# Routed experts on chosen tokens only, through DRAM blocks by index, in a scan, attention and experts kernel

### What does this kernel compute?

```python
H, E, I, TOPK, SHI = 256, 16, 176, 4, 352
logits = x2 @ gate_w.T
probs = softmax(logits)
top_w, top_i = top_k(probs, TOPK)
top_w = top_w / sum(top_w)
wfull = sum(one_hot(top_i, E) * top_w[..., None], axis=1)
gu = einsum('th,eih->tei', x2, w1)
g, u = gu[..., :I], gu[..., I:]
down = einsum('tei,ehi->teh', silu(g) * u, w2)
routed = einsum('te,teh->th', wfull, down)
sg, su = split(x2 @ sh_gu_w.T)
shared = (silu(sg) * su) @ sh_down_w.T
x = layernorm(x + hid + routed + shared)
```

### Which lines change?

The shared experts stay as they were (three tiles). For the routed ones the ranks of the chosen tokens in each expert are summed by matmul, each expert's tokens get slots in blocks of 128, and 32 indirect DMAs scatter the rows (256 values, 16 slots, 16 weights, the token's number) to DRAM. 47 blocks are then loaded one by one; a block's expert is read into a register of TensorE, which addresses the weights of all 16 experts in SBUF. Results are added by index into three DRAM arrays in turn, which are read back and added to `hid` ahead of the layernorm. The fill of the DRAM arrays is issued by ScalarE ahead of the attention.

```diff
+BLOCKS = (T * TOPK + NE * (P - 1)) // P
+ROW = D + 2 * NE + 1
+ACCS = 3
+X_BUFS, X_SEMS, Y_BUFS = 8, 4, 3
...
     def scalar(act):
+        act.wait_ge(keep["blank_made"], 2)
+        act.dma_start(keep["xs"].rearrange("(b p) f -> p b f", p=P),
+                      space.blank.rearrange("p (a f) -> p a f", a=1).to_broadcast([P, BLOCKS, ROW])
+                      ).then_inc(keep["filled"], 16)
+        for zeros in keep["acc"]:
+            act.dma_start(zeros.rearrange("(b p) f -> p b f", p=P),
+                          space.blank[:, 0:D].rearrange("p (a f) -> p a f", a=1).to_broadcast([P, ACC_ROWS // P, D])
+                          ).then_inc(keep["filled"], 16)
...
     def sync(sp):
+        def load_block(b):
+            if b < TOPK:
+                sp.wait_ge(sent[TOPK - 1 - b], 16 * TT)
+            if b >= X_BUFS:
+                sp.wait_ge(xt_ready, X0 + b - X_BUFS + 1)
+                sp.wait_ge(w_picked, b - X_BUFS + 1)
+                last = b - X_BUFS
+                sp.wait_ge(added[last % ACCS], 16 * (last // ACCS + 1))
+            if b >= X_SEMS:
+                block_loaded(sp, b - X_SEMS)
+            sp.dma_start(xg[:, b % X_BUFS, :], xs[b * P:(b + 1) * P, :]).then_inc(ld_x[b % X_SEMS], 16)
...
+        for i in range(0, TT, 2):
+            for k in range(ACCS):
+                sp.dma_start(space.accb[:, k, i:i + 2, :],
+                             acc[k][i * P:(i + 2) * P, :].rearrange("(i p) f -> p i f", p=P)).then_inc(ld_e[i // 2], 16)
...
     def gpsimd(pool):
+        for j in reversed(range(TOPK)):
+            for i in range(TT):
+                nc.gpsimd.indirect_dma_start(out=xs, out_offset=bass.IndirectOffsetOnAxis(
+                    ap=space.idx[:, i, j:j + 1], axis=0), in_=xrow[:, i, :], in_offset=None).then_inc(sent[j], 16)
+        def add_block(b):
+            k = b % ACCS
+            pool.wait_ge(y_done, Y0 + b + 1)
+            if b >= ACCS:
+                pool.wait_ge(added[k], 16 * (b // ACCS))
+            token = xg[:, b % X_BUFS, AT_TOKEN:AT_TOKEN + 1].bitcast(mybir.dt.int32)
+            nc.gpsimd.indirect_dma_start(out=acc[k],
+                                         out_offset=bass.IndirectOffsetOnAxis(ap=token, axis=0),
+                                         in_=y[:, b % Y_BUFS, :], in_offset=None, compute_op=ALU.add
+                                         ).then_inc(added[k], 16)
...
     def tensor(pe):
+        def of_expert(b, first, count):
+            return moe[:, bass.ds(experts[b], 1), first:first + count].rearrange("p a n -> p (a n)")
...
+        def gate_up_block(b):
...
+            pe.wait_ge(xl_done, X0 + b + 1)
+            if b >= 2:
+                pe.wait_ge(am_done, G0 + b - 1)
+            for c in range(DC):
+                passes = ((0, 0), (0, EW), (1, 0))
+                for q, (part, low) in enumerate(passes):
+                    mm = nc.tensor.matmul(ps[:, b % 2, 0:2 * EI], xt[part][:, b % 2, c * P:(c + 1) * P],
+                                          of_expert(b, low + c * 2 * EI, 2 * EI), start=(c + q == 0),
+                                          stop=(c + q == 3), skip_group_check=True)
+            mm.then_inc(gu_ready, 1)
...
+        for b in range(BLOCKS):
+            gate_up_block(b)
+            if b:
+                down_block(b - 1)
+            if b + 2 < BLOCKS:
+                turn_block(b + 2)
+            turn_act(b)
+        down_block(BLOCKS - 1)
...
     def scalar(act):
+        for b in range(BLOCKS):
+            silu_block(b)
+            if b:
+                take_block(b - 1)
+            if b + 2 < BLOCKS:
+                high_block(b + 2)
+            high_act(b)
+            if EARLY + b < NE:
+                high_expert(EARLY + b)
+        take_block(BLOCKS - 1)
...
     def vector(dve):
+        for b in range(BLOCKS):
+            act_block(b)
+            if b + 2 < BLOCKS:
+                pick_weight(b + 2)
+                low_block(b + 2)
+            low_act(b)
+            for e in late:
+                if e - EARLY == b:
+                    low_expert(e)
+        def last_adds(i):
+            dve.wait_ge(ld_e[i // 2], LD0 + 16 * (NE // TT + ACCS))
+            for k in range(ACCS):
+                if k:
+                    dve.wait_ge(acc_summed, LD0 + ACCS * i + k)
+                nc.vector.tensor_tensor(hid[:, i, :], hid[:, i, :], space.accb[:, k, i, :], ALU.add
+                                        ).then_inc(acc_summed, 1)
```

More of the change, by code:

```diff
@@ L68, with by_vector, loaded_c @@
 SCALE_AFTER = (58, 58, 60, 60)
+def by_vector(n):
+    return n % NS % 3 == 1 or n % NS == NS - 1
+def loaded_c(k):
+    return 16 * len(range(k, sum(not by_vector(n) for n in range(UNITS)), C_BUFS))
 class Space:
@@ L125, in __init__ @@
-        self.rest = keep["rest"]
-        self.fifth = keep["raw"][:, GM - 1, :]
+            self.top, self.mx = sb("top", [P, TT, 8]), sb("mx", [P, TT, 8])
+            self.gt, self.slots = sb("gt", [P, TT, NE], F32R), sb("slots", [P, TT, NE])
+            self.over = sb("over", [P, NE, TT])
+            self.eb_int = sb("ebi", [P, BLOCKS], mybir.dt.int32)
+            self.eb_f = sb("ebf", [P, BLOCKS])
+            self.nblk, self.ends, self.starts = (sb(n, [P, NE]) for n in ("nblk", "ends", "starts"))
@@ new lines, in __init__ @@
+            self.token_of = self.xrow[:, :, AT_TOKEN:AT_TOKEN + 1].bitcast(mybir.dt.int32)
+        with ExitStack() as ctx:
+            self.moe = ctx.enter_context(nc.sbuf_tensor("e_moe", [P, NE, 2 * EW], F32R))
+        with ExitStack() as ctx:
+            self.moe_raw = [ctx.enter_context(nc.sbuf_tensor(f"e_raw{e}", [P, 2 * EW], F32)) for e in range(NE)]
+        with ExitStack() as ctx:
+            self.accb = ctx.enter_context(nc.sbuf_tensor("e_accb", [P, ACCS, TT, D], F32))
+        with ExitStack() as ctx:
+            ctx.enter_context(nc.sbuf_tensor("e_gap2", [P, 39248], F32))
+            self.y = ctx.enter_context(nc.sbuf_tensor("e_y", [P, Y_BUFS, D], F32))
@@ new lines, in expert_raw, with rest_of_expert, pool_below, last_added @@
+    def expert_raw(e):
+        return space.moe_raw[e][:, EW:2 * EW]
+    def rest_of_expert(vector_engine, e, done):
+        return vector_engine.tensor_tensor(moe[:, e, EW:2 * EW], expert_raw(e), moe[:, e, 0:EW].bitcast(F32),
+                                           ALU.subtract).then_inc(done, 1)
+    def pool_below(e):
+        return sum(x in BY_POOL for x in range(e))
+    RANKS = ps[:, 5, 0:TT * NE].rearrange("p (t e) -> p t e", e=NE)
+    TOTALS = ps[:, 5, TT * NE:(TT + 1) * NE]
+    def last_added(k):
+        return 16 * len(range(k, BLOCKS, ACCS))
@@ new lines, in block_loaded, with load_expert @@
+    def block_loaded(engine, b):
+        engine.wait_ge(ld_x[b % X_SEMS], X_SENT + 16 * (b // X_SEMS + 1))
+    def sync(sp):
+        def load_expert(e):
+            sp.dma_start(expert_raw(e), d["moe_w"][e]).then_inc(ld_e[e % TT], 16)
+        def load_block(b):
[9 more added lines that the diff above has]
+            sp.dma_start(xg[:, b % X_BUFS, :], xs[b * P:(b + 1) * P, :]).then_inc(ld_x[b % X_SEMS], 16)
+        summed(sp, TT - 1)
+        for e in range(EARLY):
+            load_expert(e)
+        sp.wait_ge(w_done, SH_TILES)
+        sp.wait_ge(d_done, SH_TILES)
+        sp.wait_ge(routed, 2)
+        load_block(0)
+        sp.wait_ge(eh_done, EARLY)
+        sp.wait_ge(dn_ready, TT)
+        load_expert(8)
+        load_expert(9)
+        load_expert(10)
+        load_block(1)
+        load_expert(11)
+        load_expert(12)
+        load_block(2)
+        load_expert(13)
+        load_expert(14)
+        load_block(3)
+        load_expert(15)
+        for b in range(4, BLOCKS):
+            load_block(b)
+        for k in range(ACCS):
+            sp.wait_ge(added[k], last_added(k))
+        for i in range(0, TT, 2):
+            for k in range(ACCS):
+                sp.dma_start(space.accb[:, k, i:i + 2, :],
+                             acc[k][i * P:(i + 2) * P, :].rearrange("(i p) f -> p i f", p=P)).then_inc(ld_e[i // 2], 16)
@@ L1729, in gpsimd, with rest, low_expert @@
         nc.gpsimd.tensor_tensor(gate[1][:], gate_raw[:], gate[0][:].bitcast(F32), ALU.subtract).then_inc(gl_done, 1)
-        def rest(j, k, cols, high, low):
-            pool.wait_ge(high, j + 1)
+        def rest(k, cols, high, low):
+            pool.wait_ge(high, k + 1)
             nc.gpsimd.tensor_tensor(w[1][:, k, cols], raw[:, k, cols], w[0][:, k, cols].bitcast(F32),
                                     ALU.subtract).then_inc(low, 1)
-        for k in range(3):
-            rest(k, k, slice(0, 2 * D), wh_done, w_done)
+        def low_expert(e):
+            pool.wait_ge(eh_done, e + 1)
+            rest_of_expert(nc.gpsimd, e, el_pool)
@@ L1745, in gpsimd @@
[L1745 to L1751, removed]
+        for k in range(SH_TILES):
+            rest(k, slice(2 * D, 3 * D), dh_done, d_done)
+        low_expert(0)
+        pool.wait_ge(tokens_made, 1)
@@ L1800, in gate_up, with rank @@
```

(257 more changed lines are left out.)

399 lines of the change are left out of this document (168 added, 231 removed).

### Where does the old version spend its time?

The page is one execution under the profiler, slowest core; times in us unless marked ns, Lnnn a source line. Parts: engine busy times, 40 slices in busy tenths (PEclk is TensorE's granted clock), DMA queues, the critical chain, the costliest instruction groups (busy, mean ns, idle before and its releaser), DMA issues.

```text
span 770.4 us, 12306 instructions
## 1 busy us (share of the span) xinstructions
PE 733.2 (95%) x4036; PEld 572.4 (74%) x4036; DVE 568.5 (74%) x1222; ACT 458.4 (60%) x1022; POOL 343.4 (45%) x305
## 2 busy tenths in 40 slices
PE   7996899999989999999999999998999999999996
PEld 3443455455546888898889989987879888888986
DVE  3689999998899678847884876677665655647376
ACT  4699869777765467727763675475753433425153
POOL 1006989999779733513432443132334222313130
PEclk9998999999999999999999999999999999999999
DMA  8022433433221200000010110000318551515101
GB/s 326 17 76 80 111 111 96 127 102 108 68 88 57 81 29 29 29 28 29 29 56 0 45 37 28 22 22 27 117 32 226 143 159 48 162 50 169 48 0 55
DMA packets 25212, 59.02 MB, mean 77 GB/s; under 512 B 3616, under 2 KB 5152, under 8 KB 25040
## 3 DMA queue, kind: packets, MB, share of 16 engines
q1 hardware_dynamic: 25024, 58.21, 25.0%
q10 hardware_dynamic: 144, 0.26, 0.1%
HBM read 57.21 MB, written 1.25 MB: 76 GB/s over the span
## 4 chain that ended last, share of the span: by engine, by line
PE 52%; issue 18%; DVE 13%; POOL 11%; ACT 5%; DMA 0%; DVEq 0%; POOLq 0%; SPq 0%; ACTq 0%
PE ps L1036 11%; PE ps L1038 10%; PE ps L1037 10%; PE ps L551 8%; POOL a_p L1163 4%; POOL m_ring L408 3%; PE ps L500 3%; DVE m_ring L905 3%; POOL a_wl L1157 3%; PE ps L456 2%; PE ps L509 2%; PE ps L1226 2%; PE ps L555 2%; DVE e_aw L2080 1%; DVE e_sg L2072 1%
## 5 line engine op out<-in xcount | busy, mean ns | idle before, releaser
L1163 POOL TENSOR_TENSOR a_p<-a_p,a_rs 128x128 f32<-128x128 f32 x124 | 58.9, 507 | 166.4 <-DVE a_rs L1494 166.4
L551 PE MATMUL ps<-m_ring,ident 128*128 128x512 f32 x256 | 120.5, 598 | 5.5 <-POOL m_ring L408 5.4
L1733 POOL TENSOR_TENSOR e_wl<-raw,e_wh 128x512 fp32r<-128x512 f32 (+1 forms) x55 | 57.4, 1053 | 150.8 <-ACT e_wh L1873 78.2
L408 POOL TENSOR_TENSOR m_ring<-m_ring,m_c_sb 128x1024 f32<-128x1024 f32 x40 | 94.3, 2365 | 15.2 <-DVE m_ring L905 13.8
L400 POOL TENSOR_TENSOR m_ring<-m_du,m_b_sb 128x1024 f32<-128x1024 f32 x31 | 73.4, 2366 | 59.9 <-DVE m_ring L892 59.9
L551 PEld LDWEIGHTS ps<-m_ring,ident 128*128 128x128 f32 x256 | 46.8, 190 | 49.7 <-issue 37.0
L1383 ACT ACTIVATE a_p<-a_p,a_nmax 128x128 f32<-128x128 f32 (+1 forms) x128 | 57.0, 447 | 37.4 <-DVE a_nmax L1487 37.1
L1036 PE MATMUL ps<-a_rowsh,e_wh 128*128 128x512 f32 x200 | 78.2, 391 | 0.0
L1037 PE MATMUL ps<-a_rowsl,e_wh 128*128 128x512 f32 x200 | 77.9, 389 | 0.0
L1038 PE MATMUL ps<-a_rowsh,e_wl 128*128 128x512 f32 x200 | 77.9, 389 | 0.0
L905 DVE TENSOR_TENSOR_SCAN m_ring<-m_first,ps 128x1024 f32<-128x1024 f32 x32 | 72.8, 2276 | 6.6 <-ACT ps L754 4.4
(11 more groups left out here) (233 smaller groups left out, 2118.1 us busy)
## 6 DMA issues: line engine op xcount, KB each, us to landing
raw<-in_expert_w SPq DMA_DIRECT2D x30, 384.0 KB, 3.4
raw<-in_attn_w SPq DMA_DIRECT2D x20, 512.0 KB, 3.3
m_c_sb<-bc SPq DMA_DIRECT2D x40, 256.0 KB, 3.5
m_b_sb<-bc SPq DMA_DIRECT2D x32, 256.0 KB, 4.1
e_wb<-wt SPq DMA_DIRECT2D x18, 256.0 KB, 4.6
e_wb<-wt SPq DMA_DIRECT2D x4, 448.0 KB, 5.7
e_wb<-wt SPq DMA_DIRECT2D x4, 384.0 KB, 4.3
x<-in_x_tok SPq DMA_DIRECT2D x1, 1024.0 KB, 9.5
```

Of the source, the lines that this page charges most:

```text
L408: nc.gpsimd.tensor_tensor(split(slot(n)), split(slot(n)), c_sb[:, k % C_BUFS:k % C_BUFS + 1, :].to_broadcast([P, 2, HALF]), ALU.mult).then ...
L551: nc.tensor.matmul(ps[:, Y_BANK + c, :], ident[:, :], slot(n)[:, c * HALF:(c + 1) * HALF], start=False, stop=False, skip_group_check=True) ...
L1163: nc.gpsimd.tensor_tensor(p[:, b, cols], p[:, b, cols], rs[:, b, t:t + 1].to_broadcast([P, count]), ALU.mult).then_inc(norm_done, 1)
L1733: nc.gpsimd.tensor_tensor(w[1][:, k, cols], raw[:, k, cols], w[0][:, k, cols].bitcast(F32), ALU.subtract).then_inc(low, 1)
```

### What were the times without the change?

| what | before |
|---|---|
| median of 3 runs | 773.25 us (772.03 to 774.5) |
| profiled execution, span | 770.4 us |
| TensorE busy | 733.2 us, 95% |
| VectorE, ScalarE, GpSimd busy | 568.5, 458.4, 343.4 us |
| DMA | 59.02 MB, mean 77 GB/s |
| chain that ended last | TensorE 52%, issue 18%, VectorE 13%, GpSimd 11%, ScalarE 5% |

### Faster or slower?

New time over old: 1.0786, so slower.

The kernel after took 834.25 us (833.07 to 836.63) beside 773.01 us of the kernel before: ratio 1.0786, 95% interval 1.0751 to 1.0821, so slower by 61 us. The prediction said 764 us in 728 to 808.

A forecast was written before the change was run, and what follows sets the result against it. It took TensorE to bound the expert tiles the change removes; shared experts and routing to near 597 us, fourth block near 618, 43 blocks to near 740, then 25 us summed to 765 us; predicted 764 us, range 728 to 808.

The forecast's parts named there:

- the sum: Whole kernel: shared experts and routing end near 597 us, then block loop, final adds and layernorm, giving 765 us.
- the first scatter: Ahead of the routed experts: row scatters run one by one on GpSimd from about 577 us.
- the fourth block: Start of the routed experts: this block's rows arrive near 618 us, after the 32 scatters.
- the 43 blocks behind it: Routed experts after the early blocks: 2.75 to 2.9 us each, ending near 740 us.
- the tail: Behind the last block: last indirect add and reload about 8 us, then 24 adds and the layernorm, 25 us together.
- what bounds the kernel before: Expert tiles of the old kernel: TensorE bounds a group of five, busy 41.77 us of 42.
- The pace of a block: Routed-expert loop over three engines: about 2.7 us for each block, with waits 2.9 us.
- four steps of ScalarE and three of VectorE in a row: Within a block, done in order: ScalarE steps about 0.35 to 0.4 us each, VectorE steps near 0.4 us each.
- TensorE's work alone: Within a block: twelve matmuls and four transposes estimated at 2.1 us, 99 us for 47 blocks.
- the start of the blocks: From scattering at about 577 us to block four near 618 us, priced from GpSimd's 1.05 us and a 4.6 us landing.
- The slower way that it named: Routed experts: a scatter holds GpSimd 2 us or a block takes 3.3 us, then 790 us; slower overall had chance 0.41.
- the routed tiles before: Old kernel's routed experts: four groups of five tiles and part of the first, about 180 us, which the change removes.

### Why was the prediction wrong?

**The main cause, and the step that failed: a piece of the change that the sum left out.** The prediction added up the experts only, and took over from the kernel before the time at which they can begin: it put the first of the 32 indirect DMAs that scatter the rows (scatters) at 577 us. It started at 610.65 us. The change also fills 10.5 MB of DRAM, and ScalarE issues these four DMAs in its own stream ahead of the attention; the sum put that at nothing. ScalarE stood still for 35.7 us there and TensorE, waiting for its results, did 11.86 us of work in 45. With the same fills issued by SyncE the kernel took 799.86 us, 34.4 us less than the 834.25 us, at the same DMA traffic. That is more than half of the 61 us by which it became slower, and half of the 70 us by which the prediction missed. Of it, about 24 us are the issue of the second to fourth fill behind the first, and about 11 us the wait for the row of blank values that the fills copy and that GpSimd has to make first: with only the first fill and that wait left on ScalarE the kernel took 810.58 us.

In the prediction's terms the traced execution of 831.8 us lies 67 us above its sum of 765: the first scatter came 34 us late, the fourth block another 8, the 43 blocks behind it took 17 us more, and the tail 8.

**Right: what bounds the kernel before. The pace of a block: right in size, in part by luck.** TensorE was busy 41.77 of 42 us in a group of expert tiles. For a block the prediction gave 2.7 us, 2.9 with waits, from four steps of ScalarE and three of VectorE in a row; the steady loop takes 2.69 us. But the circle that closes is another: down (the block's second product, 0.98 us on TensorE), three steps of ScalarE (the result weighted, the high part of a later block's tokens, the high part of the activations), one of VectorE (their low part), down again. That the activations' high part stands behind other work on ScalarE it had named; silu, product and transpose, which it counted in, run beside the circle, and TensorE's down, which those seven steps leave out, stands in it. TensorE's work alone, some 2.1 us by its estimate, would have been too low by a fifth.

**Missed in size: the start of the blocks.** From the first scatter to the fourth block the prediction allowed 41 us; it took 49.2 us (610.65 to 659.82). It priced a scatter from a GpSimd instruction of 1.05 us. Most hold GpSimd 0.96 to 1.37 us, 0.30 us lie between two, and the last is issued 42.5 us after the first, 1.37 us for each. It then has to land (4.0 us) and the block to be loaded (2.6 us); the prediction named one landing, of 4.6 us.

**Missed: nothing was allowed for stalls in the first blocks.** The prediction let 43 blocks follow at 2.75 to 2.9 us, 118 to 125 us. They took 139 us, from 659.8 to 799.2. GpSimd holds the indirect adds of the first blocks (the DMAs that add a block's results to the sums in DRAM) behind the low parts of four experts' weights, which wait for ScalarE, and ScalarE then waits 3.3 and 6.7 us for those adds. Moving the four low parts to VectorE, on top of the moved fills, gave 8.2 us back. Of what stands ahead of them, leaving out 24 of the 32 scatters gave 10.8 us more, and leaving out the loads of the blocks' expert numbers into TensorE's registers, which the prediction did not mention, another 12.7 us. The last two leave out needed work, so they bound what the start costs rather than show a better kernel.

**Missed in size: the tail.** Forecast were 25 us behind the last block; it took 32.6 us from the last result (799.2 us) to the end. The last add and the read-back end at 809.6 us, 10.4 us in place of 8, and the 24 additions with the layernorm took 22.2 us in place of 17. No run takes the tail apart.

**The slower way that it named was not the one.** It set 790 us if a scatter held GpSimd 2 us or a block took 3.3 us; measured were 1.10 us and 2.69 us. Even so, with the fills on SyncE the kernel is slower than before by 3.4% (1.0309 to 1.0376), so the experts alone lose too. None of the variants measured gains much from the routing: with the fills moved, the low parts moved, 24 scatters and all register loads left out it took 768.18 us, only 0.6% less than before. 47 blocks at 2.6 us are 122 us in place of the 180 us or so that the prediction put on the routed tiles before, but in that run the first block's gate-up comes at 601.7 us, the last block ends at 735.8 us, and the tail takes another 32 us.

### To carry to other kernels

Read a diff for what each engine's own stream has to pass on the way, also in stages that the change is not about: a DMA issued by a computing engine costs it the wait ahead of the issue and, behind a large DMA of its own that is still being worked off, nearly the time of that one too (24.72 us here). When large uniform work becomes many small dependent blocks, price a block by the circle through the engines, and then price ramp and tail separately, with every landing in them. A wait that is taken away gives back only what the next wait in line allows: here leaving out 24 scatters, some 32 us of GpSimd's time, gave 10.8 us.

### What did the runs show of the hardware?

- In after, VectorE's 16-wide pick of a block's weights, with two SBUF inputs, took 2.42 us beside a low part of 2.79 us on GpSimd, against 0.23 us alone; over the 10 picks in 655 to 700 us the mean was 971 ns, and 229 ns in the run without these low parts on GpSimd. The Trainium skill states this in "SBUF — State Buffer", section "SBUF: two separate sides": the shared port pair is an exclusive lock, held for the whole instruction, also between a VectorE operation with two SBUF inputs and a GpSimd operation that reads SBUF. The trace agrees, by the 2.42 us.
- Loading 47 expert numbers into TensorE's registers holds it about 16 us (16.2 to 16.9 us of standstill in the traces that have them), some 0.35 us each, with no instruction in the trace: the profile puts it down to "issue" or to a DMA that had long landed. Without the loads TensorE goes on to the first block without that standstill.
- In the slice within the 33 us standstill of TensorE in the attention the granted clock is 0.5, and behind the 17 us standstill ahead of the first block matmuls still run at that lower level (1.2 GHz; granted clock 0.50 from 643 to 650 us): six for gate and up took 2.12 us at 645.0 us, and 1.21 us at 664.6 us, at 2.4 GHz. Part of what an idle TensorE costs comes behind the wait.
